# Attention values multiplied with 32 weight columns a head instead of 17

### What does this kernel compute?

```python
# layer 0: 3136 queries, 784 pooled keys, two softmax mixtures a head
attn = softmax(einsum('bnd,bdk->bnk', q, k2) / temperature, axis=2)
attn = (attn * pi.reshape(-1, 1, 1)).reshape(B * N_HEAD, m, N, N2).sum(1)
out = einsum('bnk,bvk->bnv', attn, vt)
...
# layer 1: 3136 queries, 3136 keys, a bias for each pair and head
sim = einsum('bhdi,bhdj->bhij', q, k) * scale + bias[None]
attn = stable_softmax(sim)
out = einsum('bhij,bhdj->bhdi', attn, v)
```

### Which lines change?

The matmul of each slot takes 32 adjacent columns of the value table from the slot's first on, and writes 32 partitions of `PV`. The slots stay 17 columns apart in the table, so the 15 further columns are those of the next slots or tile. The table has a tail of 32 columns of ones for the last slot, and the second half of layer 0's table moves from tile 7 to tile 8, so that the columns behind the first half's last slot are not another group's. The partitions of `PV` that were zero hold the products of the further columns; the output projection still weights them with zero.

```diff
+VW1 = 4 * (HD + 1)
...
-        vals = [sb(f"vals{k}", [128, TILES1, 4, HD + 1]) for k in range(2)]
+        vals_flat = [sb(f"vals{k}", [128, TILES1 * VW1 + 32]) for k in range(2)]
+        vals = [v[:, 0:TILES1 * VW1].rearrange("k (a s d) -> k a s d", s=4, d=HD + 1) for v in vals_flat]
...
-        vals0 = [vals[1][:, 7 * k:7 * k + 7, :, :] for k in range(2)]
+        vals0 = [vals[1][:, 8 * k:8 * k + 7, :, :] for k in range(2)]
...
-                G.memset(vals[k][:, :, :, :], 1.0).then_inc(ones_set, 1)
+                G.memset(vals_flat[k][:, :], 1.0).then_inc(ones_set, 1)
...
-                table = vals[unit.group % 2] if unit.biased else vals0[unit.group % 2]
+                table, slot = (vals_flat[unit.group % 2], unit.tile(kt)) if unit.biased else (vals_flat[1], 8 * (unit.group % 2) + kt)
                 for h in range(4):
-                    last = mm(P[32 * h:32 * h + HD + 1, PV, 0:QB], table[0:kr, unit.tile(kt), h, :], probs[0:kr, s % 3, h, :],
+                    at = VW1 * slot + (HD + 1) * h
+                    last = mm(P[32 * h:32 * h + 32, PV, 0:QB], table[0:kr, at:at + 32], probs[0:kr, s % 3, h, :],
                               start=kt == 0, stop=kt == unit.tiles - 1, skip_group_check=True)
```

### What does the profiler show before the change?

One profiled execution on the slowest core, in us unless ns is written; L12 is line 12 of the kernel. 1 busy time (PEld: TensorE's weight loads), 2 busy tenths in 40 slices (PEclk: granted clock), 3 DMA queues, 4 the chain that ended last, 5 costly groups with the idle time before them and its releaser, 6 DMA issues.

```text
span 3568.0 us, 65152 instructions
## 1 busy us (share of the span) xinstructions
PE 3379.5 (95%) x25058; PEld 1109.2 (31%) x25058; DVE 2592.2 (73%) x7577; ACT 2174.2 (61%) x2662; POOL 844.9 (24%) x903
## 2 busy tenths in 40 slices
PE   6989889889988999999999999999999999999997
PEld 2222222222223223334333333333333333333322
DVE  6867888888865778776776776787777677878710
ACT  3766777877777126664666655555665455665664
POOL 2243443434426111220101222101132011010100
PEclk7978999999979569999999999999999999999998
DMA  1121110000002011011111111112111112111100
GB/s 57 16 38 39 45 45 18 20 20 21 20 16 83 23 31 36 24 27 35 33 49 48 30 29 29 44 31 78 34 27 27 35 33 72 28 34 32 27 6 12
DMA packets 144349, 120.67 MB, mean 34 GB/s; under 512 B 59304, under 2 KB 139064, under 8 KB 143784
## 3 DMA queue, kind: packets, MB, share of 16 engines
q1 hardware_dynamic: 117864, 90.53, 9.7%
q0 software_dynamic: 26176, 25.98, 3.0%
HBM read 111.50 MB, written 14.59 MB: 35 GB/s over the span
## 4 chain that ended last, share of the span: by engine, by line
PE 78%; issue 9%; DVE 7%; ACT 3%; POOL 2%; DMA 1%; POOLq 0%; SPq 0%; ACTq 0%
PE P L795 24%; PE P L780 15%; PE P L744 12%; PE P L759 10%; PE P L733 6%; DVE maxes L1127 5%; PE P L817 5%; PE P L875 2%; PE P L764 1%; ACT probs L1012 1%; PE P L835 1%; ACT q_two L1027 1%; POOL high L615 1%; PE P L854 1%; PE P L849 1%
## 5 line engine op out<-in xcount | busy, mean ns | idle before, releaser
L1012 ACT ACTIVATE probs<-P 128x896 f32<-128x896 f32 (+1 forms) x2184 | 1907.3, 914 | 1151.5 <-PE P L780 884.3
L1148 DVE CUSTOM_DVE_ANT_1 junk<-P,mstage 128x448 bf16<-128x448 f32 x2800 | 1629.7, 622 | 515.1 <-PE P L744 496.6
L795 PE MATMUL P<-probs,vals 128*17 128x448 f32 (+2 forms) x8736 | 1080.5, 568 | 1.8 <-ACT sums L1090 1.3
L1127 DVE TENSOR_REDUCE maxes<-P 128x1 f32<-128x392 f32 (+1 forms) x1600 | 813.2, 559 | 204.3 <-PE P L733 197.9
L780 PE MATMUL P<-bstage,flip 128*64 128x448 f16 x5488 | 678.0, 362 | 0.0
L744 PE MATMUL P<-keys,q_stack 48*128 48x448 f16 x2800 | 594.7, 390 | 3.8 <-DVE maxes L1148 2.9
L759 PE MATMUL P<-q_two,keys 49*128 49x448 f16 (+1 forms) x3136 | 549.2, 395 | 14.9 <-ACT probs L1012 14.8
L733 PE MATMUL P<-keys,q_stack 24*128 24x392 f16 (+1 forms) x1600 | 401.8, 357 | 86.0 <-DVE maxes L1127 56.5
L759 PEld LDWEIGHTS P<-q_two,keys 49*128 49x128 f16 (+1 forms) x3136 | 195.4, 140 | 637.2 <-ACT probs L1012 529.3
L615 POOL TENSOR_SCALAR high<-projected,cst 128x448 f16<-128x448 f32 x112 | 157.3, 1405 | 852.5 <-ACT projected L1021 849.1
L780 PEld LDWEIGHTS P<-bstage,flip 128*64 128x64 f16 x5488 | 257.6, 108 | 307.5 <-issue 196.6
(11 more groups left out here) (128 smaller groups left out, 1470.1 us busy)
## 6 DMA issues: line engine op xcount, KB each, us to landing
mstage<-g_bias SPq DMA_DIRECT2D x392, 124.0 KB, 2.8
bstage<-g_bias SPq DMA_DIRECT2D x28, 558.0 KB, 5.2
keys<-d_rden POOLq DMA_DIRECT2D x42, 224.0 KB, 5.0
rwide<-d_rden POOLq DMA_DIRECT2D x42, 224.0 KB, 4.9
g_bias<-t_cols SPq DMA_DIRECT2D x112, 69.8 KB
mstage<-g_bias SPq DMA_DIRECT2D x56, 123.8 KB, 3.0
wg<-in_wg POOLq DMA_DIRECT2D x12, 386.0 KB, 4.3
src<-in_x SPq DMA_DIRECT2D x2, 1568.0 KB, 8.9
```

Source lines behind the costliest of these rows:

```text
L795: last = mm(P[32 * h:32 * h + HD + 1, PV, 0:QB], table[0:kr, unit.tile(kt), h, :], probs[0:kr, s % 3, h, :], start=kt == 0, stop=kt == uni ...
L1012: A(probs[0:kr, s % 3, 2 * p:2 * p + 2, :], P[0:kr, 2 * p:2 * p + 2, 0:QB], ACT.Exp).then_inc(exp_done, 1)
L1127: V.tensor_reduce(out=maxes0[0:size, unit.i % 2, t, HALVES[r], c:c + 1], in_=P[0:size, bank_of(job), 0:HALF], op=ALU.max, axis=AX.X).then_ ...
L1148: V.tensor_tensor_reduce(out=junk[0:size, PLAN.nth[job] % 4, :].rearrange(rows, x=W), in0=P[0:size, bank_of(job), 0:QB].rearrange(rows, x= ...
```

### How fast was the old version?

| | |
|---|---|
| median of 2 runs | 3568.83 us (3565.86 to 3571.79) |
| profiled execution | 3569.85 us, span 3568.0 us, mean granted clock 0.94 |
| TensorE matmul busy | 3379.5 us, 95% |
| TensorE weight load busy | 1109.2 us, 31% |
| VectorE busy | 2592.2 us, 73% |
| ScalarE busy | 2174.2 us, 61% |
| value matmuls (L795) | 8736 instructions, busy 1080.5 us, 24% of the chain that ended last |

### Faster or slower?

The edit cost 0.99% of the run time.

With 32 columns a head the kernel took 3611.82 us (median of 11 runs, 3589.24 to 3626.52), against 3574.48 us (median of 10 runs, 3565.86 to 3591.34) for the kernel before. The ratio is 1.0099, with a 95% interval of 1.0072 to 1.0126: slower by 1.0%.

A forecast was written before the change was run, and what follows sets the result against it. The prediction took TensorE to bound the second layer. Nothing was removed; longer weight loads added 14 us if all exposed, taken as 8 us since the growth might be hidden, giving 3577 us, range 3560 to 3610.

The forecast's parts named there:

- The longer load: Value matmuls, both layers: 15 more columns add 13 ns a load, one exposed round a step, 14 us if all exposed.
- Nothing removed, four heads side by side before and after: Value matmuls: 448 moving columns and the number of instructions stay; four heads overlap before and after, nothing is removed.
- The second layer: Second layer: TensorE bounds it, busy 698.05 of 700 us, so what the change adds to TensorE is paid in full.
- The size: Whole kernel: 8 us added, 3577 us; chance of staying within 2% 0.94.
- The warning of a lower clock: TensorE: fuller strips could lower the granted clock, adding to the slower end of 3626 us; no size of its own.
- its slower side: Both layers: four heads' loads not parallel, each 13 ns longer, 57 us, 3626 us; slower by over 2% 0.05.

### Why the prediction missed the size

**The longer load, right.** The work goes in steps of one block of keys, 7 steps to a unit of the first layer. The prediction put 15 more columns at 13 ns a load and one exposed round of loads a step, 14 us over the 1092 steps if all of it is exposed. One load went from 95 to 108 ns. At full clock, two units of the first layer (14 steps) went from 33.92 to 34.08 us, 11 ns a step, and 200 steps of the second layer from 599.85 to 601.89 us, 10 ns a step. By the Trainium skill, "TensorE: Matmul & The Clock Gate", section "LDWEIGHTS (loading the stationary operand)", a load grows with its columns at P / 1.2 ns, an estimate of 12.5 ns for 15 columns; the trace agrees with that slope (13 ns), while the whole load of 17 columns takes 95 ns here.

**Nothing removed, four heads side by side before and after, right.** The value matmuls of a step hold the chain for 0.89 us instead of 0.88.

**The second layer, right, though the profiles hide it.** The prediction said that what is added there is paid in full. From its first bias matmul to its last the layer took 2232.7 us after and 2233.5 us before, which looks like nothing. But it spent about 27 us at the half clock after and 48 us before. At about a third lost of each, these 21 us make up for the 7 us that 10 ns a step cost over its 700 steps. Two other kernels had the same half clock in this layer, 34 us each: with 32 columns here it took 2235.4 us, with 17 columns 2227.6 us, which is 7.8 us less. The kernel with 32 columns in this layer alone had a ratio of 1.0003 (0.9961 to 1.0045), whose interval has room for a cost of this size.

**The size, wrong: one term was too small and one was missing.** The sum was 8 us and the medians lie 37 us apart (3611.82 against 3574.48 us, ratio 1.0099, interval 1.0072 to 1.0126). The median is just above the top of the forecast range, 3610 us. About 6 of the 35 us between the forecast, 3577 us, and the median come from its base: it started from the median of two runs, 3568.83 us, where ten runs gave 3574.48 us. The first failed step is that the growth of 14 us was taken as 8 because it might be hidden, in the loads or, in the first layer, behind other engines. Little was hidden: of the 13 ns of a load a step paid 10 to 11 ns at full clock, and at the same mean clock the kernel is 11 to 15 us slower, an estimate from a straight line through the spans and mean clocks of all executions. The second failed step is that the sum held TensorE's granted clock fixed. Its median over the executions went from 0.935 (the kernel before, in the rounds of the other kernels) to 0.927. That is some 465 and 527 us at the half clock (1.2 GHz). The same line gives 27 us for 0.01 of mean clock, so the lost clock costs about 22 us. Together the two make 33 to 37 us.

**Where it shows.** In the two profiled executions the second layer begins at 1351.6 us instead of 1311.6. Of these 40 us, 12 arise before step 112 of the first layer's 392 steps (its exp starts at 411.5 instead of 399.4 us) and 27 in the 224 steps that follow (608.7 us instead of 581.3).

**The warning of a lower clock, right in kind, and wrong in cause where that was tested.** The prediction named a lower clock "from fuller strips" as an extra on its slower side. Most of the loss by the clock is in the first layer, and in its middle fuller strips are not the cause. Over the same 224 steps there, the clock was 0.97 before and 0.92 after; with 32 columns in this layer alone it was 0.92, and 0.92 again with zeros in 15 of the 32. A kernel with 17 columns whose matmuls stream 7 more columns, so that a step is as long as the wide one's, had 0.90. A kernel with 32 columns whose matmuls stream 7 fewer, so that a step is as short as the narrow one's, had 0.97. For the rest of the kernel the warning is not refuted: the median clock of the whole kernel was 0.9345 with the narrow kernel and the longer step and 0.9315 with the wide one and the shorter step, against 0.935 before.

**The main cause.** The loss has two parts. The longer weight loads make each step 10 to 11 ns longer, in both layers: 11 to 15 us. And with 32 columns in the first layer TensorE spends more time at the half clock: about 22 us. The first part is shown by the same steps at full clock and by the executions at the same mean clock. That the second part comes with the width in the first layer is shown by the kernel that has it there alone (ratio 1.0055, 1.0020 to 1.0090, median clock 0.930), by the one that has it in the second layer alone (median clock 0.936) and by the new table layout with 17 columns (ratio 0.9996, 0.9958 to 1.0033, median clock 0.933). That the clock follows the length of the step, 11 ns more or less, is shown for the middle of the first layer alone, by the two kernels that cross the width with the step's length: the four kernels with the short step took 581 to 585 us for the 224 steps there, the four with the long one 607 to 618 us. The trace of the kernel before shows what comes just ahead of one fall of the clock in this layer: the end of a unit, where TensorE has little work while VectorE takes the last maxima. The chain (start, length, what), and the clock by stretch:

```profile
595.12 0.57 DVE maxes L1127
595.69 0.02 issue
595.72 0.23 DVE negmax L1133
595.94 2.81 DVE maxes L1127 x6
598.75 0.14 issue
598.88 0.35 PE P L857
```

```profile
594.00:598.00 4.00, 3.58 (x27) 1.16 (x23) 3.51 (x9) 2.65 (x4) 0.00 (x0) 1.00 0.00 0
598.00:600.00 2.00, 1.43 (x8) 0.56 (x7) 1.85 (x5) 0.43 (x1) 0.00 (x0) 1.00 0.00 0
600.00:602.00 2.00, 1.74 (x11) 0.31 (x11) 0.97 (x2) 1.03 (x2) 0.00 (x0) 0.61 0.00 0
```

TensorE was busy for 1.43 of 2 us, and then the clock fell from 1.00 to the half clock within the next 2 us. The Trainium skill, same page, section "A second HAM failure mode: psum-queue depth-cycling", describes a kernel whose clock goes back and forth between the two rates because TensorE idles briefly between groups of matmuls. The trace agrees so far as it shows both levels within one layer and a short pause ahead of this fall. That the longer step shifts such pauses so that more of them end in a fall is argued, not shown; which of them end in a fall, and why, stays open.

**What stays open.** What sets the clock outside the middle of the first layer isn't known. The totals of the two crossing kernels don't mirror the middle stretch: narrow and longer gave 1.0023 (0.9994 to 1.0052), wide and shorter 1.0036 (1.0009 to 1.0062). The start of the layer and the passage to the second move on their own; from 850 to 1360 us the wide kernel with the shorter step had a clock of 0.74, against 0.80 before. And the ratios of the kernels wide in one layer alone add up to 1.0058, below the 1.0099 of both. At the same clock their costs of 8 and 9 us do add up to about the whole, so the rest of the difference lies in the clock; the intervals are wide enough for the ratios to agree.

### What carries over to other kernels?

Where another engine leaves TensorE pauses and its clock already goes up and down, read the granted clock by stretch before pricing an edit in nanoseconds: here 10 to 11 ns a step, 11 to 15 us in all, came out as 37 us. An edit that costs a step a little belongs to a forecast whose upper end is set by the time that the clock could lose, not by the sum of the added durations. Where executions differ in their mean clock, compare those with the same clock: that separates what an edit adds from what the clock takes. A layer whose time hasn't changed may hide a cost behind a higher clock, so compare a stretch of the same steps at full clock too. To tell a property of an instruction (its width) from its time, change the time by another means in both directions and see which of the two the clock follows, in the stretch and in the whole kernel.

### What did the runs show of the hardware?

The falls of the clock in the middle of the first layer repeat closely from kernel to kernel when the step is equally long: the kernel before, the kernel with the layout alone and the wide one with the shorter step all had 0.97 from 450 to 850 us, with 700, 701 and 697 VectorE instructions, and two kernels wide in the first layer, with data and with zeros, both had 0.92, with 674 and 675. Over the 224 steps of the middle the four kernels with the short step agree within 4 us (581.3 to 584.9), and the three with 32 columns and the long one within 2 us (607.5 to 608.7). A float32 weight load went from 95 to 108 ns as it went from 17 to 32 columns, and the eight loads of a step overlap: they kept the loading side busy for 133 ns a step with 17 columns and 158 ns with 32, and the step grew by 10 ns. The same 200 steps at full clock agree within 0.1 us from kernel to kernel (599.85 and 599.79 us with 17 columns, 601.89 and 601.89 us with 32). Among executions of one program, 0.01 of mean granted clock went with 27 us of span. Zeros in 15 of 32 weight columns changed neither the clock in that stretch nor the kernel's ratio (1.0051 against 1.0055).
